# Edge sort of a graph layer: flags kept bucket-innermost, rank lookup with an operand in PSUM, first list taken after four sort groups, table gate one step later

## The diff under test

The flags of a group are made bucket-innermost, one copy of each of two buffers, and both the fold and the values use them. The other order, which the lookup needs, is made by `mark` at the end of the group before, from the bucket numbers broadcast (in PSUM from group 7 on) in place of a stored table. The lookup reads the base counts from PSUM, not from ScalarE's copy of them. The first list is taken after 4 groups (5 before), the second after 10 (12 before); the fetches of the first begin in group 5, of the second in group 12 (6 and 14 before). A block whose count is below what was read gets its count raised to it by a matmul, where before the program took its slow path. Six table steps go beside a group (5 before), and the gate of a pair comes three steps behind its transposes (2 before). The number of fetches, 294, stays.

```diff
-G1 = 5
-G2 = 12
-PER = 5
+GS = (4, 10)
+G1 = GS[0]
+PER = 6
-CUT = 14
+STARTS = (G1 + 1, 12)
 def begun(g):
-    if g <= CUT:
-        return max(0, NB * KA * (g - G1 - 1)) // (CUT - G1 - 1)
-    return NB * KA + (EARLY - NB * KA) * (g - CUT) // (NG - CUT)
+    w = max(0, sum(g >= n for n in STARTS) - 1)
+    lo, hi = NB * sum(KS[0:w]), min(EARLY, NB * sum(KS[0:w + 1]))
+    end = (STARTS + (NG,))[w + 1]
+    return lo + max(0, (hi - lo) * (g - STARTS[w])) // (end - STARTS[w])
...
 # GpSimd
-                gated(n - 2)
+                gated(n - 3)
-                    gated(turn_of(g, i) - 2)
+                    gated(turn_of(g, i) - 3)
...
-                fetch1(lo, lo + 8)
+                at = [lo + (hi - lo) * i // 9 for i in (5, 7)]
+                fetch1(lo, at[0])
                 send(g - 1, 0)
-                fetch1(lo + 8, lo + 11)
+                fetch1(at[0], at[1])
                 send(g - 1, 1)
-                fetch1(lo + 11, hi)
+                fetch1(at[1], hi)
...
 # VectorE
-            v.tensor_copy(buckets.rearrange("p b h j -> p b (h j)"), iotab[:, 0:NB].unsqueeze(2).broadcast_to([P, NB, GC]))
...
+            def numbers(g):
+                return iota2 if g > G1 + 2 else iotab[:, 0:NB]
+
             def flag(g):
                 k = g % 2
                 if g >= 2:
                     dve.wait_ge(s_base, g - 1)
-                step(v.tensor_tensor(flags4[k],
-                                     hib[:, g * GC:(g + 1) * GC].rearrange("p (h j) -> p h j", h=2).unsqueeze(1)
+                step(v.tensor_tensor(flagsj[k], hib[:, g * GC:(g + 1) * GC].rearrange("p (h j) -> p h j", h=2).unsqueeze(3)
+                                     .broadcast_to([P, 2, HC, NB]),
+                                     numbers(g).unsqueeze(1).unsqueeze(1).broadcast_to([P, 2, HC, NB]), ALU.is_equal))
+                v.tensor_tensor(folded[k], flagsj[k][:, :, 0:HC // 2, :], flagsj[k][:, :, HC // 2:HC, :],
+                                ALU.add).then_inc(s_flag, 1)
+
+            def mark(g):
+                step(v.tensor_tensor(flags4, hib[:, g * GC:(g + 1) * GC].rearrange("p (h j) -> p h j", h=2).unsqueeze(1)
                                      .broadcast_to([P, NB, 2, HC]),
-                                     buckets, ALU.is_equal))
-                v.tensor_tensor(folded[k], flags4[k][:, :, :, 0:HC // 2], flags4[k][:, :, :, HC // 2:HC],
-                                ALU.add).then_inc(s_flag, 1)
-
-            def spread_flags(g):
-                b = iota2 if g > G1 + 1 else iotab[:, 0:NB]
-                step(v.tensor_tensor(flagsj, hib[:, g * GC:(g + 1) * GC].unsqueeze(2).broadcast_to([P, GC, NB]),
-                                     b.unsqueeze(1).broadcast_to([P, GC, NB]), ALU.is_equal))
+                                     numbers(g).unsqueeze(2).unsqueeze(3).broadcast_to([P, NB, 2, HC]), ALU.is_equal))
...
             def lookup(g):
-                k = g % 2
                 dve.wait_ge(s_bs, g + 1)
-                v.tensor_tensor(halved(prod[:, 0:NB * GC], HC), flags4[k],
-                                base2[k][:, :, 0, :]...broadcast_to([P, NB, 2, HC]),
+                v.tensor_tensor(halved(prod[:, 0:NB * GC], HC), flags4,
+                                bank[0][:, 0:4 * NB]...[:, :, 0, :]...broadcast_to([P, NB, 2, HC]),
                                 ALU.mult).then_inc(s_prod, 1)
...
             def place(g):
-                for n, at, least in ((G1, 5, KA), (G2, 6, HEAD)):
-                    if g == n - 1:
-                        v.tensor_scalar(part[0:VB, at:at + 1], bank[2][0:VB, 0:1], edge(least), None, ALU.is_lt)
+                if g + 1 in GS:
+                    step(v.tensor_scalar(lack[0:VB, :], bank[2][0:VB, 0:1].broadcast_to([VB, 2]), floor_of(g + 1), -1.0,
+                                         ALU.subtract, ALU.mult))
+                    step(v.tensor_scalar(lack[0:VB, :], lack[0:VB, :], 0.0, None, ALU.max))
...
 # VectorE, the loop over the groups
-                spread_flags(g)
                 values(g, 0)
...
                 hot(g, 1)
+                pair(g, 5)
+                if g + 1 < NG:
+                    mark(g + 1)
...
 # ScalarE, front
                 if g >= 2:
-                    act.wait_ge(s_prod, g - 1)
                     act.wait_ge(s_tot, g)
 # TensorE, above
                 if g:
-                    pe.wait_ge(s_bs, g)
+                    pe.wait_ge(s_prod, g)
                 for j in range(HC // 2):
-                    m = mm(bank[0][:, 0:4 * NB], lowerb, folded[k][:, :, :, j].rearrange("p b h -> p h b")...)
+                    m = mm(bank[0][:, 0:4 * NB], lowerb, folded[k][:, :, j, :]...)
 # TensorE, total
+                if g in GS:
+                    mm(bank[2][0:VB, 0:2], ident[0:VB, 0:VB], lack[0:VB, :], False, False)
```

More of the change, by code:

```diff
@@ L168, in build @@
         carve = Carve(rows_t, 2056 + 1024, RW)
[L169 to L172, removed]
         bxc3 = carve(3 * NP2).rearrange("p (c i) -> p c i", i=3)
@@ L187, in halved @@
             return t.rearrange("p (b h j) -> p b h j", h=2, j=j)
-        flags4 = [halved(carve(NB * HC, BF16), HC) for k in range(2)]
-        flagsj = carve(NB * HC, BF16).rearrange("p (n b) -> p n b", b=NB)
-        folded = [halved(carve(NB * HC // 2, BF16), HC // 2) for k in range(2)]
+        flags4 = halved(carve(NB * HC, BF16), HC)
+        flagsj = [carve(NB * HC, BF16).rearrange("p (h j b) -> p h j b", h=2, b=NB) for k in range(2)]
+        folded = [carve(NB * HC // 2, BF16).rearrange("p (h j b) -> p h j b", h=2, b=NB) for k in range(2)]
         base2 = [carve(2 * NB, BF16).rearrange("p (h v b) -> p h v b", h=2, b=NB) for k in range(2)]
@@ L198, in build @@
         rank2 = bank[4][:, 2 * GC:3 * GC]
-        buckets = halved(carve(NB * HC, BF16), HC)
         prod = carve((NB + HC) * HC, BF16)
@@ L206, in build @@
         lastb = carve(1, BF16)
+        lack = carve(2)
         startb = carve(2, BF16).rearrange("p (i n) -> p i n", n=2)
         startr = carve(1)
-        bound = carve(6)
+        bound = carve(len(KS) + 4)
+        bxr = carve(HG)[0:3, :]
+        bxh = carve(HG // 2, BF16)[0:3, :]
+        bxm = carve(HG // 2, BF16)[0:3, :]
+        bxf = carve(HG)[0:3, :]
         carve = Carve(rows_t, 0, RW)
@@ L395, in build @@
         s_pd = [sem(f"s_pd{k}") for k in range(2)]
-        s_list = [sem(f"s_list{k}") for k in range(3)]
+        s_list = [sem(f"s_list{k}") for k in range(len(KS) + 1)]
         s_p3 = sem("s_p3")
@@ L510, in tile_of @@
         def tile_of(n):
[L511 to L515, removed]
+            w = sum(n >= NB * sum(KS[0:i + 1]) for i in range(len(KS)))
+            i, u = divmod(n - NB * sum(KS[0:w]), KS[w])
+            return NB * w + i, u, u == KS[w] - 1
         parts = ((0, 2 * FIRST), (2 * FIRST, NB))
         support_bank = (3, 4, 5, 7)
-        STEPS = (0, KA, HEAD, TL - 2, TL - 1, TL)
+        pieces = (0, CH * KA) + tuple(NB * sum(KS[0:i]) for i in range(1, len(KS)))
+        STEPS = tuple(sum(KS[0:i]) for i in range(len(KS) + 1)) + (TL - 2, TL - 1, TL)
         def edge(c, n=VB):
@@ L526, in floor_of @@
         def floor_of(g):
-            return edge(0 if g < G1 else KA if g < G2 else HEAD)
+            return edge(STEPS[sum(g >= n for n in GS)])
         EARLY = NT1 - 14
         def begun(g):
-            if g <= CUT:
-                return max(0, NB * KA * (g - G1 - 1)) // (CUT - G1 - 1)
-            return NB * KA + (EARLY - NB * KA) * (g - CUT) // (NG - CUT)
+            w = max(0, sum(g >= n for n in STARTS) - 1)
+            lo, hi = NB * sum(KS[0:w]), min(EARLY, NB * sum(KS[0:w + 1]))
+            end = (STARTS + (NG,))[w + 1]
+            return lo + max(0, (hi - lo) * (g - STARTS[w])) // (end - STARTS[w])
         early = {g: (begun(g), begun(g + 1)) for g in range(G1, NG)}
@@ L591, in _ @@
             heads(0, CH, NB, s_list[1])
-            sp.wait_ge(s_run, 32 * G2)
-            heads(1, 0, NB, s_list[2])
+            for i in range(1, len(KS)):
+                sp.wait_ge(s_run, 32 * GS[i])
+                heads(i, 0, NB, s_list[1 + i])
             sp.wait_ge(s_slow, 1)
@@ L599, in _ @@
             with sp.If_ne(slow, 0):
-                for k in range(3):
+                for k in range(len(KS) + 1):
                     sp.wait_ge(s_list[k], 32)
@@ L621, in _ @@
             for k in range(2):
-                sp.wait_ge(s_pd[k], 16 * NB)
+                sp.wait_ge(s_pd[k], 16 * len(range(k, len(KS) * NB, 2)))
             with sp.If_ne(slow, 0):
@@ L692, in fetch1 @@
                 for n in range(lo, hi):
-                    if n in (0, CH * KA, NB * KA):
-                        pool.wait_ge(s_idx, 1 + (n > 0) + (n > CH * KA))
+                    if n in pieces:
+                        pool.wait_ge(s_idx, 1 + pieces.index(n))
                         pool.sem_inc(s_tick, 1)
@@ L791, in gather @@
                 if b % CH == 0:
-                    pool.wait_ge(s_idx, 4 + b // CH)
```

(34 more changed lines are left out.)

## The program it belongs to

```python
x = x + gnn(layernorm(x), edge_index=(src, dst), edge_weight, W, a1, a2)   # 6250 nodes, 256 features, 106250 edges
    support = x @ W
    r_D     = sigmoid(support @ a2)
    gated   = r_D * support                                   # the table of gated rows
    out     = segment_sum(gated[col] * edge_values, row)      # rows are gathered by col, summed by row
    sumnorm = segment_sum(edge_values * r_D[col], row)
    out     = out / sumnorm ; ... activations
x = x + attention_ffn(layernorm(x))                           # 8 heads, 64 slices
```

## Where the time went without the edit

| | before |
|---|---|
| median of 3 runs | 1522.57 us (1518.93 to 1522.73) |
| profiled execution | 1522.95 us, span 1521.1 us |
| busy: PE / DVE / POOL / ACT | 1260.8 / 1021.0 / 998.7 / 357.6 us |
| chain that ended last, by engine | POOL 32%, PE 24%, issue 19%, DMA 11%, DVE 11% |
| mean granted TensorE clock | 0.917 of full speed |

### One profiled run, no edit

How to read it: one execution, slowest core, us unless ns; L and a number is a source line. 1 busy time by engine, 2 the same in 40 slices (tenths; PEclk the granted TensorE clock), 3 DMA queues, 4 the chain that set the end, 5 groups by cost and what they waited for, 6 DMA issues and landing times.

```text
span 1521.1 us, 21470 instructions
## 1 busy us (share of the span) xinstructions
PE 1260.8 (83%) x6147; PEld 900.7 (59%) x6147; DVE 1021.0 (67%) x2790; ACT 357.6 (24%) x1174; POOL 998.7 (66%) x969
## 2 busy tenths in 40 slices
PE   4888788788888887767888888888888888888998
PEld 3666577667776666534555454645545555455787
DVE  7865998879777686344866766667676677765322
ACT  0433111111000000001332333333233333323232
POOL 0567477777777777767777777777777777771000
PEclk9899788989998899878999999999999999989999
DMA  8111344465444444556444445444444444441022
GB/s 257 51 55 52 37 111 121 116 135 140 125 133 129 133 130 132 139 111 116 115 116 111 115 115 114 117 113 114 116 109 115 112 115 115 111 111 52 22 76 72
DMA packets 158694, 166.47 MB, mean 109 GB/s; under 512 B 84303, under 2 KB 129251, under 8 KB 158588
## 3 DMA queue, kind: packets, MB, share of 16 engines
q0 software_dynamic: 42848, 114.59, 28.7%
q1 hardware_dynamic: 94572, 31.24, 8.9%
q10 hardware_dynamic: 21168, 19.35, 4.2%
HBM read 136.73 MB, written 28.38 MB: 109 GB/s over the span
## 4 chain that ended last, share of the span: by engine, by line
POOL 32%; PE 24%; issue 19%; DMA 11%; DVE 11%; POOLq 2%; ACT 1%; SPq 0%; DVEq 0%; ACTq 0%
PE bank L1617 23%; POOL rows L796 19%; POOL rows L699 11%; DMA rows<-gated_rows_dram,ring_i 7%; DVE big L889 2%; POOLq L788 2%; DVE big L920 1%; POOL sorted_edges_dram L687 1%; DMA rows<-gated_rows_dram,lg 1%; DVE big L1006 1%; DMA sorted_edges_dram<-big,idx 1%; DMA srec<-sorted_edges_dram 1%; DVE big L881 1%; DVE S L1068 1%; DVE big L897 0%
## 5 line engine op out<-in xcount | busy, mean ns | idle before, releaser
L1617 PE MATMUL bank<-rows,S 128*128 128x257 f32 (+1 forms) x2254 | 655.2, 415 | 156.1 <-DMA rows<-gated_rows_dram,ring_i 111.9
L796 POOL DMA_INDIRECT rows<-gated_rows_dram,ring_i x564 | 545.3, 967 | 177.6 <-issue 157.6
L1617 PEld LDWEIGHTS bank<-rows,S 128*128 128x128 f32 x2254 | 415.3, 201 | 359.5 <-DMA rows<-gated_rows_dram,ring_i 205.7
L699 POOL DMA_INDIRECT rows<-gated_rows_dram,lg x294 | 323.4, 1100 | 97.1 <-issue 78.0
L1617 PE MATMUL bank<-big 128*98 128x80 f32 (+2 forms) x1741 | 191.4, 275 | 63.7 <-DVE big L920 62.4
L1617 PEld LDWEIGHTS bank<-big 128*98 128x98 f32 (+1 forms) x1741 | 187.3, 192 | 76.4 <-issue 73.9
L1239 DVE TENSOR_SCALAR S<-iota,lof,srec 128x128 f32<-128x128 f32 x637 | 176.9, 353 | 3.4 <-PE bank L1617 3.3
L1250 DVE TENSOR_TENSOR ag<-bank,ovr 128x257 f32<-128x257 f32 x49 | 20.9, 427 | 200.2 <-PE bank L1617 200.2
L1617 PE MATMUL bank<-big,lg 128*128 128x128 bf16 (+3 forms) x586 | 107.7, 341 | 23.1 <-DVE big L876 14.7
L1617 PE MATMUL bank<-Wxs,xT 128*128 128x512 f32 x196 | 110.8, 693 | 0.1
L1476 ACT COPY ovr<-bank 128x257 f32<-128x257 f32 x98 | 36.6, 374 | 315.6 <-PE bank L1617 309.8
(11 more groups left out here) (243 smaller groups left out, 1412.6 us busy)
## 6 DMA issues: line engine op xcount, KB each, us to landing
overflow_sums_dram<-ovr ACTq DMA_DIRECT2D x98, 128.5 KB
rows<-gated_rows_dram,ring_i POOLq DMA_INDIRECT x564, 2.8
gated_rows_dram<-rows SPq DMA_DIRECT2D x49, 128.5 KB, 2.4
ovr<-overflow_sums_dram SPq DMA_DIRECT2D x49, 128.5 KB, 2.3
out_dram<-S SPq DMA_DIRECT2D x48, 128.0 KB, 1.7
rows<-gated_rows_dram,lg POOLq DMA_INDIRECT x294, 3.0
res<-in_x_dram SPq DMA_DIRECT2D x1, 4352.0 KB
xn<-overflow_sums_dram ACTq DMA_DIRECT2D x33, 128.5 KB, 3.0
```

What stands on the lines that cost most here:

```text
L699: pool.indirect_dma_start(rows[:, turn(n), :], None, gtab[:, :], bass.IndirectOffsetOnAxis(ap=ring1[:, n:n + 1], axis=0)).then_inc(s_row[t ...
L796: pool.indirect_dma_start(rows[:, slot(b, u), :], None, gtab[:, :], bass.IndirectOffsetOnAxis(ap=ring_i[:, b // CH % 2, n:n + 1], axis=0)) ...
L1617: return nc.tensor.matmul(o, l, r, start=start, stop=stop, skip_group_check=True)
```

## Measured

Faster: a run takes 3.6% less time than it did.

| | before | after |
|---|---|---|
| median | 1522.40 us (4 runs, 1518.93 to 1522.73) | 1466.76 us (4 runs, 1465.63 to 1467.36) |
| ratio | | 0.9639, 95% interval 0.9622 to 0.9655 |
| span of the profiled execution | 1521.1 us | 1463.8 us |
| first and last start of a table fetch | 181.7 and 650.5 us | 154.9 and 591.3 us |
| from first to last | 468.8 us | 436.4 us |

The kernel is 3.6% faster, outside the forecast range. The two traces put the gain in two places: the first fetch starts 26.8 us earlier, and the stage of the fetches is 32.4 us shorter though it has one sort group more. Behind it nothing was won: 1.9 us more.

What follows compares the result with a forecast made beforehand. The prediction took GpSimd as the limit while the sort runs beside the fetches. It summed 1522.5 - 13 (earlier start) - 4 (later gate) + 5 (added group) + 4 (slower comparison) = 1514 us, range 1501 to 1525.

Steps and rivals of the forecast that it cites:

- the price of a fetch: Fetch stage, GpSimd: a fetch takes 1.10 us with 0.33 us idle ahead; the 294 fetches and their order stay.
- The step that failed: Lookup on VectorE: already slow, and ScalarE's copy still waited for, so its operand in PSUM gives nothing.
- the comparison that goes from 0.96 to 1.78 us: VectorE's flags: about 1.8 us, 0.8 us more in each of 26 groups, mostly hidden by GpSimd; 4 us remain.
- The earlier start: Ahead of the fetches: one of five groups drops out, table steps spread over the others; some 13 us less.
- The later gate: Ahead of the gates: one step later hides most of VectorE's 32.5 us wait; 4 us counted, TensorE being close behind.
- One group more beside the fetches: Fetch stage: one more group falls into it, with two sends of about 2.5 us each; adds 5 us.
- The way to the other side: First wave: VectorE limits, start gains only 5 us, groups lose 0.3 us each; 1529 us; slower given 0.13.

## Looking back

### Why the prediction was wrong

The direction and the first half of the mechanism were right; the range was missed because a cost of the kernel before was taken for part of GpSimd's work.

**The main cause.** Beside the fetches GpSimd is the limit, and the prediction said so. It read the mean fetch, 1.10 us, as the price of a fetch, and kept it. But the median was 953 ns: a minority of fetches ran up to 3.6 us, because GpSimd was held while VectorE multiplied or compared with all its operands in SBUF. In the fetch stage the change gives the rank lookup an operand in PSUM, and, from group 7 on, one of the two comparisons that make the flags; the other had one already. The 294 fetches then last 290.0 us in sum, not 323.4, and the stage shrinks from 468.8 to 436.4 us. With the lookup's operand alone put back into SBUF the stage was 462.8 us and the kernel took 1492.0 us, against 1466.8: 25.3 us (21.3 by the ratios to the kernel before, 0.9779 and 0.9639) for an operand that leaves VectorE's own time at 1.78 us. With the operands of both comparisons in SBUF too it took 1546.6 us. The fetches beside a lookup, or beside the comparison that follows it, took together 35.4 us more than their median of 0.953 us each in the trace of the kernel before and 0.6 us in that of the changed kernel.

**The step that failed** is the one on the lookup's operand: "The lookup was slow already, and ScalarE's copy is still waited for, so PSUM gives nothing." That priced the operand by VectorE's duration and by the waits, and not by what it does to another engine. The same step then charged 4 us for the comparison that goes from 0.96 to 1.78 us. It does last so long, but the slow comparison with an operand in PSUM held no fetch in the stage, where the fast one in SBUF had prolonged the stretch in which GpSimd was held: of the 19 fetches of the kernel before that were held beside a lookup, 16 ended 0.83 us behind it.

**The earlier start**, forecast at 13 us for one sort group fewer ahead of the fetches: with the lists taken after 5 and 12 groups again and five table steps beside a group, the first fetch came 14.0 us later. The size was right, in part by luck: the forecast took 26 us for a group with five steps and 30 for one with six, and in the changed kernel they took 20.0 to 20.3 and 22.3 us.

**The later gate**, forecast at 4 us: with the gate two steps behind its transposes again, where the change has three, the first fetch came 11.9 us later and the kernel took 1478.4 us. The term was put at a third of its size. Of VectorE's wait for ScalarE 14.7 us went (24.7 to 10.0), and most of that was won. The prediction cut the term for TensorE being close behind, but the same change took 2.0 us a group from TensorE there.

**TensorE** wasn't in the sum. Its matmuls over the folded flags read a contiguous operand where it was strided, 530 to 269 ns, 52.4 us less busy time. With those matmuls done three times, which gave 38.4 us of it back, the first fetch came 4.8 us later, the stage of the fetches kept its length (436.7 us) and the kernel took 1470.4 us, with the same ratio within its interval.

**One group more beside the fetches**, forecast at 5 us: 1.5 us by the run with the lists taken after 5 and 12 groups.

**The sum by the trace.** Start: 14.0 + 11.9 + 4.8 = 30.7 us from runs that undid one thing each, against 26.8 found, so they overlap a little. Stage: 26.4 us for the lookup's operand, less 1.5 for the added group, of 32.4. The rest, 7.5 us, goes to the comparison behind the lookup, which left SBUF too. That is read from the traces: with the lookup alone in SBUF 20 of 21 fetches ended 0.83 us behind the lookup and the time beyond the median was 26.2 us; with the fast comparison in SBUF behind it most ended 0.83 us behind the comparison, and it was 35.4 us, 9.2 more. No run put the fast comparison back by itself.

**The way to the other side** that was named, VectorE as the limit in the first wave, didn't come: from 180 to 240 us VectorE was busy for 56.4 of 60 us, but GpSimd's 48 instructions took 45.7 us and 0.30 us of issue ahead of each, which fills the 60. VectorE isn't far behind: from 300 to 400 us it was busy for 95.5 of 100 us, where it had been for 81.9.

### What to carry to other kernels

When the limit is GpSimd issuing indirect DMAs, compare the median of its instructions with their mean, and look in the timeline at what VectorE runs beside the long ones: a slower form with one operand in PSUM can beat a fast one that reads SBUF alone. Compare where a long instruction ends with where the suspects end: the same distance behind one of them, time after time, names it. An experiment that moves a stride from one engine to another tests both. Repeating the work of one engine comes nearer to testing it alone, but read the granted clock beside it.

### What the runs showed of the hardware

- An indirect DMA of GpSimd took 0.95 us beside a `tensor_tensor` with one operand in PSUM, 2.30 us beside the same one with both in SBUF, and 4.24 us beside two of those in a row. The 16 fetches held until the comparison in the kernel before ended 0.82 to 0.84 us behind it, and 20 of 21 in the run with the lookup in SBUF 0.82 to 0.83 us behind the lookup. A `tensor_tensor` of 0.57 us that read SBUF alone, 0.04 us behind, added nothing; one of 3.53 us held the fetches until 0.35 to 0.40 us behind its end. The Trainium skill, "SBUF — State Buffer", section "Who interferes with whom", has the rule: VectorE with two inputs in SBUF contends with a GpSimd instruction that reads SBUF, and with at most one it doesn't. The trace agrees, with those numbers. The section also infers that a `tensor_tensor` takes only the read interface of the shared port pair, where descriptor generation needs the write interface. These indirect DMAs have their offsets in SBUF, and with 2.30 us against 0.95 they were held all the same; whether in reading the offsets or in making the descriptors, no run here shows.
- A matmul whose bf16 moving operand lay 32 bytes apart from element to element lasted 530 ns (busy time 0.37 us each), contiguous 269 ns (0.12 us each); VectorE writing 784 bf16 elements with that step took 3.53 us, contiguous 0.59 us. The Trainium skill, "SBUF — State Buffer", section "Door 1: The DMA port swizzle", names lines of 16 bytes in SBUF and a penalty for each access that crosses to a new one. The trace agrees in kind: a step of 32 bytes puts each element in another line, and TensorE's busy time was three times as long and VectorE's write six times. How much of either is the lines' doing, no run here parts.
